# Group boundary of two attention phases reordered on three engines, and the start and weight loads of the phase before them rearranged

### What does this kernel compute?

```python
# x: (128, 64, 160); ctx: (128, 64, 256)
q, k, v = x @ Wq.T, ctx @ Wk.T, ctx @ Wv.T                  # 20 heads of 8
x = softmax(q k^T / sqrt(8)) v @ Wo.T + bo + x              # phase ip; its second, image part has no tokens
n = layer_norm(x, g1, b1)
x = x + softmax((n @ wq)(n @ wk)^T / 8) (n @ wv) @ wo + bo  # phase self, 20 heads of 64
n = layer_norm(x, g2, b2)
x = x + softmax((n @ wq)(ctx @ wk)^T / 8) (ctx @ wv) @ wo + bo   # phase cross
n = layer_norm(x, g3, b3)
a, gate = split(n @ w1 + b1)
x = (a * gelu(gate)) @ w2 + b2 + x                          # phase ff
```

### Which lines change?

Four parts.

1. In `self` and `cross`, PE's step 0 now does all transposes of rows and context first, then the score, then the projections; the transpose of the fourth quad's probabilities comes after the keys. The rows' second part goes to the bank `turned` in place of `proj[1]`, and the context's second half to `proj[1]` in place of half of the `out` bank. The wait of `times_values` on the context's low parts goes. DVE takes all low parts ahead of the maximum and the shift.
2. In `ip`, the identity is loaded first and has a semaphore of its own; the context is loaded ahead of x; the wait for all other plain loads moves to the first users (POOL's masking, PE's first value projection) and is dropped ahead of DVE's program.
3. The splitter of `ip`'s own weights has four staging tiles in place of two.
4. The 24 pieces of `self`'s weights were split at two a step in groups 0 (6 pieces), 1 (10) and 15 (8) of `ip`. Now they are split at one a step, five a group, in groups 1 to 5, and DVE does its part ahead of `add_up`. ACT's and DVE's programs have six groups written out ahead of the loop, where they had two.

```diff
@@ -71,11 +71,11 @@
     return not (isinstance(g, int) and g < 0)
 
 
-def over_groups(engine, body):
-
-    body(0, True, False, True)
-    body(1, True, True, True)
-    with engine.Fori(2, GROUPS - 1) as g:
+def over_groups(engine, body, unrolled=2):
+
+    for g in range(unrolled):
+        body(g, True, g > 0, True)
+    with engine.Fori(unrolled, GROUPS - 1) as g:
         body(g, True, True, True)
     body(GROUPS - 1, True, True, False)
     body(GROUPS, False, True, False)
...
@@ -130,34 +130,36 @@
 
     TIMES = [(0, s) for s in range(4, UNITS)] + [(g, s) for g in (1, GROUPS - 1) for s in range(UNITS)]
 
-    def __init__(self, nc, ctx, tag, loads, jobs):
-        self.loads, self.jobs, self.first = loads, jobs, loads.jobs
-        self.stage = [ctx.enter_context(nc.sbuf_tensor(f"{tag}_stage{i}", [P, PIECE], F32)) for i in range(2)]
+    def __init__(self, nc, ctx, tag, loads, jobs, depth=2, times=TIMES):
+        self.loads, self.jobs, self.first, self.depth, self.times = loads, jobs, loads.jobs, depth, times
+        self.stage = [ctx.enter_context(nc.sbuf_tensor(f"{tag}_stage{i}", [P, PIECE], F32)) for i in range(depth)]
         self.arrived = []
         for n in range(len(jobs)):
-            loads.arrivals[n % 2] += 16
-            self.arrived.append(loads.arrivals[n % 2])
+            loads.arrivals[n % depth] += 16
+            self.arrived.append(loads.arrivals[n % depth])
         loads.jobs += len(jobs)
-        assert len(jobs) < len(self.TIMES)
+        assert len(jobs) < len(times)
 
     def load(self, act, n):
         if n < len(self.jobs):
             source, hi, lo = self.jobs[n]
-            if n >= 2:
-                act.wait_ge(self.loads.split, self.first + n - 1)
-            act.dma_start(self.stage[n % 2][:, 0:source.shape[1]], source).then_inc(self.loads.staged[n % 2], 16)
+            if n >= self.depth:
+                act.wait_ge(self.loads.split, self.first + n - self.depth + 1)
+            act.dma_start(self.stage[n % self.depth][:, 0:source.shape[1]], source)\
+               .then_inc(self.loads.staged[n % self.depth], 16)
 
     def round_hi(self, act, n):
         if n == 0:
-            self.load(act, 0)
-        self.load(act, n + 1)
+            for first in range(self.depth - 1):
+                self.load(act, first)
+        self.load(act, n + self.depth - 1)
         source, hi, lo = self.jobs[n]
-        act.wait_ge(self.loads.staged[n % 2], self.arrived[n])
-        act.activation(hi, self.stage[n % 2][:, 0:source.shape[1]], ACT.Copy).then_inc(self.loads.rounded, 1)
+        act.wait_ge(self.loads.staged[n % self.depth], self.arrived[n])
+        act.activation(hi, self.stage[n % self.depth][:, 0:source.shape[1]], ACT.Copy).then_inc(self.loads.rounded, 1)
 
     def rest_lo(self, dve, n):
         source, hi, lo = self.jobs[n]
-        stage, w = self.stage[n % 2], source.shape[1]
+        stage, w = self.stage[n % self.depth], source.shape[1]
         dve.wait_ge(self.loads.rounded, self.first + n + 1)
         if lo is None:
             for r in (REM, 3 * REM):
@@ -169,8 +171,8 @@
 
     def at(self, body, step, split, behind=0):
 
-        if isinstance(body, int) and (body, step) in self.TIMES:
-            n = self.TIMES.index((body, step)) - behind
+        if isinstance(body, int) and (body, step) in self.times:
+            n = self.times.index((body, step)) - behind
             if 0 <= n < len(self.jobs):
                 split(n)
 
@@ -494,7 +496,8 @@
             c_turned = sem("c_turned")
             c_rounded = sem("c_rounded")
             c_split = sem("c_split")
-            c_bank = [sm.y[:], sm.out[:, 0, :]]
+            c_bank = [sm.y[:], sm.proj[1][:]]
+        x_bank = [sm.proj[0], sm.turned]
 
 
 
...
@@ -630,21 +633,19 @@
                     one = front if x >= 1 else tail
                     splitter.at(g, s, lambda n: splitter.rest_lo(dve, n), behind=1)
                     if s == 0 and front:
-                        ln.rest_lo(dve, sm.proj, g, 0)
+                        for part in range(2):
+                            ln.rest_lo(dve, x_bank, g, part)
                     if s == 6 and tail:
                         ln.add(dve, sm.y, g - 1, 1)
                         ln.add(dve, sm.y, g - 1, 2)
-                    if not late and one:
-                        sm.maximum(dve, *before(g, x, 1))
-                    if s == 0 and front:
-                        ln.rest_lo(dve, sm.proj, g, 1)
-                    if not late and one:
-                        sm.shift(dve, *before(g, x, 1))
                     if s == 0 and front and cross:
                         for c in range(2):
                             dve.wait_ge(c_rounded, 2 * g + c + 1)
                             dve.tensor_tensor(c_lo[:, c, :], c_bank[c], c_hi[:, c, :].bitcast(F32),
                                               ALU.subtract).then_inc(c_split, 1)
+                    if not late and one:
+                        sm.maximum(dve, *before(g, x, 1))
+                        sm.shift(dve, *before(g, x, 1))
                     if late and one:
                         sm.add_up(dve, *before(g, x, 1))
                         sm.invert(dve, *before(g, x, 1))
@@ -681,6 +682,8 @@
                 if u == 0:
                     if cross:
                         pe.wait_ge(c_split, 2 * g + 2)
+                    elif g > 0:
+                        pe.wait_ge(v_in, g * UNITS)
                 else:
                     pe.wait_ge(v_in, g * UNITS + u)
                 if cross:
@@ -732,8 +735,6 @@
                 pe.wait_ge(v_in, g * UNITS + v_needed[w])
                 if g * QUADS + w > 0:
                     pe.wait_ge(o_in, 2 * (g * QUADS + w))
-                if cross and w == 2:
-                    pe.wait_ge(c_split, 2 * min(g + 2, GROUPS))
                 for z in range(2):
                     for k in range(4):
                         r, t = divmod(k, 2)
@@ -764,15 +765,15 @@
                     if part == 0:
                         pe.wait_ge(k_in, g * UNITS)
                     else:
-                        pe.wait_ge(v_in, g * UNITS)
-                ln.transpose(pe, identity, sm.proj, g, part)
+                        pe.wait_ge(sm.copied, 2 * (g * QUADS - 2))
+                ln.transpose(pe, identity, x_bank, g, part)
 
             def turn_context(g, c):
                 pe.wait_ge(c_arrived, 16 * (g + 1))
                 if c == 0:
                     pe.wait_ge(ln.added, TILES * (g + ln.done - 1))
                 elif g > 0:
-                    pe.wait_ge(o_in, 2 * (g * QUADS - 3))
+                    pe.wait_ge(v_in, g * UNITS)
                 for t in range(TILES):
                     last = pe.transpose(c_bank[c][:, t * P:(t + 1) * P], c_x[:, t, c * P:(c + 1) * P], identity[:])
                 last.then_inc(c_turned, 1)
@@ -782,7 +783,11 @@
                     x, late = divmod(s, 2)
                     one, two, three = (front if x >= n else tail for n in (1, 2, 3))
                     if s == 0 and front:
-                        turn(g, 0)
+                        for part in range(2):
+                            turn(g, part)
+                        if cross:
+                            for c in range(2):
+                                turn_context(g, c)
                     if s > 0 and front:
                         project_queries(g, s)
                     if s == 4 and g == 1:
@@ -792,19 +797,12 @@
                     if not late and one:
                         score(*before(g, x, 1))
                     if s == 0 and front:
-                        turn(g, 1)
-                        if cross:
-                            turn_context(g, 0)
-                            turn_context(g, 1)
-                    if s == 0 and two:
-                        sm.transpose(pe, identity, *before(g, x, 2), 0)
-                    if s == 0 and front:
                         project_queries(g, s)
                     if not late and three:
                         times_values(*before(g, x, 3))
                     if front:
                         project_keys(g, s)
-                    if s > 0 and two:
+                    if two:
                         sm.transpose(pe, identity, *before(g, x, 2), late)
                     if s == 5 and tail:
                         project_out(g - 1, 1)
@@ -991,12 +989,12 @@
         wv_sb = sb("wv", [P, 2, DIM])
         wo_sb = sb("wo", [P, 2, DIM])
         mask_sb = sb("mask", [P, 4])
-        plain = [(identity[:], eye), (mask_sb[:], mask), (ln.bias[:], row(bo)),
+        plain = [(mask_sb[:], mask), (ln.bias[:], row(bo)),
                  (wv_sb[:], wv.rearrange("(c p) n -> p c n", p=P)), (wo_sb[:], wo.rearrange("(c p) n -> p c n", p=P))] + early
         loads.plain += 16 * len(plain)
         loaded = loads.plain
-        own = Splitter(nc, ctx, tag + "_own", loads, weights.jobs)
-        splitter = Splitter(nc, ctx, tag, loads, following.jobs)
```

(38 more changed lines are left out.)

### Where does the old version spend its time?

One profiled execution on the slowest core, in us unless ns is written; L12 is line 12 of the kernel. 1 busy time (PEld: TensorE's weight loads), 2 busy tenths in 40 slices (PEclk: granted clock), 3 DMA queues, 4 the chain that ended last, 5 costly groups with the idle time before them and its releaser, 6 DMA issues. The chain is left out here.

```text
span 2849.9 us, 91820 instructions
## 1 busy us (share of the span) xinstructions
PE 2701.5 (95%) x39168; PEld 2268.0 (80%) x39168; DVE 1405.0 (49%) x2289; ACT 1484.7 (52%) x2638; POOL 824.8 (29%) x584
## 2 busy tenths in 40 slices
PE   6899999899999999999979999999999999999999
PEld 4677777678888888888867888888888888877888
DVE  4777878554444444444525333433333433334554
ACT  4565766456555655565535445555555545542222
POOL 2343444222223222222212222222222222223443
PEclk8899999899999999999999999999999999999999
DMA  2211121210000000000111000001000010001211
GB/s 77 65 45 55 56 61 52 62 43 16 16 17 29 16 16 21 25 16 16 37 55 32 23 23 23 23 28 32 23 23 23 23 30 23 16 11 48 70 56 51
DMA packets 132908, 97.95 MB, mean 34 GB/s; under 512 B 5088, under 2 KB 132576, under 8 KB 132576
## 3 DMA queue, kind: packets, MB, share of 16 engines
q1 hardware_dynamic: 123936, 82.97, 10.2%
q10 hardware_dynamic: 8640, 9.70, 1.2%
HBM read 71.69 MB, written 20.97 MB: 33 GB/s over the span
## 5 line engine op out<-in xcount | busy, mean ns | idle before, releaser
L272 POOL TENSOR_TENSOR cross_sm_e<-cross_sm_e,cross_sm_inverse 128x1024 f32<-128x1024 f32 x80 | 152.5, 1906 | 850.4 <-DVE cross_sm_inverse L255 850.4
L272 POOL TENSOR_TENSOR self_sm_e<-self_sm_e,self_sm_inverse 128x1024 f32<-128x1024 f32 x80 | 152.6, 1907 | 658.7 <-DVE self_sm_inverse L255 658.7
L248 DVE TENSOR_REDUCE cross_sm_total<-cross_sm_e 128x16 f32<-128x1024 f32 x80 | 97.6, 1220 | 271.5 <-ACT cross_sm_e L259 271.4
L591 ACT ACTIVATE cross_outs<-cross_sm_out 128x512 f32<-128x512 f32 x160 | 88.8, 596 | 201.6 <-PE cross_sm_out L745 177.2
L757 PE MATMUL self_sm_y<-self_wo,self_outs 128*128 128x160 f32 x1280 | 186.4, 301 | 4.2 <-DVE ln_xo L453 3.5
L757 PE MATMUL cross_sm_y<-cross_wo,cross_outs 128*128 128x160 f32 x1280 | 186.5, 301 | 2.2 <-DVE ln_xo L453 1.5
L757 PEld LDWEIGHTS self_sm_y<-self_wo,self_outs 128*128 128x128 f32 x1280 | 180.6, 191 | 9.6 <-issue 4.9
L757 PEld LDWEIGHTS cross_sm_y<-cross_wo,cross_outs 128*128 128x128 f32 x1280 | 181.0, 191 | 7.0 <-issue 2.2
L231 DVE TENSOR_REDUCE cross_sm_top<-cross_sm_scores 128x16 f32<-128x1024 f32 x80 | 97.8, 1223 | 177.6 <-PE cross_sm_scores L724 177.5
L248 DVE TENSOR_REDUCE self_sm_total<-self_sm_e 128x16 f32<-128x1024 f32 x80 | 97.5, 1219 | 167.4 <-ACT self_sm_e L259 167.4
L591 ACT ACTIVATE self_outs<-self_sm_out 128x512 f32<-128x512 f32 x160 | 88.8, 596 | 172.5 <-PE self_sm_out L745 148.8
(11 more groups left out here) (202 smaller groups left out, 7346.1 us busy)
## 6 DMA issues: line engine op xcount, KB each, us to landing
x<-ln_xo SPq DMA_DIRECT2D x48, 320.0 KB, 2.5
ln_x<-x SPq DMA_DIRECT2D x48, 320.0 KB, 3.5
ln_xr<-x SPq DMA_DIRECT2D x48, 320.0 KB, 3.2
ip_c_x<-in_ctx SPq DMA_DIRECT2D x16, 512.0 KB, 5.8
cross_c_x<-in_ctx SPq DMA_DIRECT2D x16, 512.0 KB, 4.0
ip_x<-in_x SPq DMA_DIRECT2D x16, 320.0 KB, 4.3
ln_xr<-in_x SPq DMA_DIRECT2D x16, 320.0 KB, 3.8
out<-ln_xo SPq DMA_DIRECT2D x16, 320.0 KB, 2.4
```

The costliest lines, as they stand in the source:

```text
L248: dve.tensor_reduce(self.total[:], self.e[w % 3][:], axis=AX.X, op=ALU.add).then_inc(self.summed, 1)
L272: pool.tensor_tensor(e, e, self.inverse[:].rearrange("p r q -> p (r q)").unsqueeze(2).broadcast_to([P, 16, 64]), ALU.mult).then_inc(self.n ...
L591: act.activation(outs[:, 2 * w + z, :].rearrange("p (k b i) -> p k b i", k=4, b=2), sm.out[:, :, z * 256:(z + 1) * 256].rearrange("p b (k ...
```

### How fast was the old version?

| | |
|---|---|
| time, median of 3 runs | 2844.88 us (2841.98 to 2848.4) |
| the profiled execution | 2851.72 us, span 2849.9 us |
| mean granted TensorE clock, as a share of full speed | 0.979 |
| PE busy (matmul) | 2701.5 us, 95% of the span |
| PE weight load, overlapped | 2268.0 us, 80% |
| DVE busy | 1405.0 us, 49% |
| ACT busy | 1484.7 us, 52% |
| POOL busy | 824.8 us, 29% |

### What did the forecast say?

PE, busy for 95% of the span, was taken to bound the kernel. Cross 28, self 8, start 5 and weight pieces 5 us sum to 46 us off 2844.9: about 2799 us, range 2782 to 2817.

### Did it help?

The edit saved 2.6% of the run time.

The changed kernel takes 2770.86 us (median of 4 runs, 2768.78 to 2773.58), beside 2845.86 us for the kernel before in the same session. The ratio is 0.9738, 95% interval 0.9721 to 0.9755: 75 us, where 46 were forecast. The time lies under the whole range.

What follows compares the result with a forecast made beforehand.

Steps and rivals of the forecast that it cites:

- The term for the start: Start of ip: PE's waits of 10.2 and 4.1 us shrink, the first projection starts earlier; 5 us.
- Cross: forecast 28 us: In cross, PE's 15 waits for the context's low parts, 29.2 us in all, nearly vanish; 28 us back.
- Self: forecast 8 us: In self, PE's 7.9 us wait for the second low part, behind the maximum, goes; 8 us with small neighbours.
- Weight pieces: forecast 5 us net: In ip, pieces leave group 1 and the little-busy last group for groups 2 to 5, where DVE is fairly full; 5 us net.
- The strongest way to the slower side: At 30 boundaries waits only move behind ACT's roundings and value copy (48 us), pieces cost 10 more: 2856 us; slower 0.03.

### Why the direction was right and the size was wrong

The main cause of the measured 2.6% is the boundary of groups in self and cross: the place where one group of 512 tokens passes to the next, and where PE stood waiting for DVE's subtractions. With that part of the change alone the kernel came to 0.9834 of the time before (0.9818 to 0.985), which is 47 us of 2845.9. The weight pieces' new times alone came to 0.9933 (0.9916 to 0.995), 19 us. The new start alone came to 1.0005 (0.9994 to 1.0016). Boundary and weight pieces together came to 0.976, the whole to 0.9738. So the direction was no luck: the wait that the prediction named as the largest was the largest gain. Two terms of its sum were too small, cross by 12 us and the weight pieces by 14; with them its 46 us become 72, beside 75 measured. The term for the start was not borne out.

**Cross: forecast 28 us, measured 40. The mechanism was right, the term too small.** The prediction said that PE's 15 waits of 1.94 us for the context's low parts would go, since they stood on DVE behind a maximum and a shift of 1.2 us each. They went: a usual group takes 65.8 us in place of 67.8. What it left out is the clock: it put the half-clock time behind the waits at nothing. Before, the granted clock fell to 1.2 GHz, half of 2.4, right behind some of those waits: PE waits until 1666.98 us, and from 1667.2 on a stretch of 3.4 us has half the clock. The kernel before, the wait and then the stretch (columns: stretch, its us, busy us of PE, weight load, DVE, ACT and POOL, granted clock, share of the DMA engines, GB/s):

```profile
1665.00:1667.00 2.00, 0.06 (x4) 0.05 (x3) 1.84 (x3) 0.60 (x1) 0.00 (x0) 1.00 0.72 216
1667.20:1670.60 3.40, 3.40 (x68) 2.97 (x60) 0.00 (x0) 1.08 (x2) 0.00 (x0) 0.50 0.04 10
```

The same came in every third group, 204.8 us apart (1872.0, 2076.8, 2281.6, 2486.4), and such a group took 69.3 us in place of 67.8. A sixth stretch stands behind the first boundary's wait (1530.6). In the clock's record the half-clock stretches in cross sum to 41.0 us before and to 20.5 after, so these six are the difference. Half of that difference is lost work: 29.2 us of waits and 10.2 us of clock make 39.4, and the phase fell by 39.7. The run that only put DVE's low parts first tests this sum: its waits fell by 20.1 us (29.2 to 9.1), its half-clock time to the same 20.5, which gives 30.3; cross fell from 1115.9 to 1085.6 us, 30.3. It kept PE's order and banks, and a wait of 0.6 us at each boundary, and no half clock followed. So the half clock hung on the longer wait and not on PE's order.

The Trainium skill, page "TensorE: Matmul & The Clock Gate", section "HAM oscillation — how this bites in real kernels", tells of a kernel in which PE waits for data at every tile and starts the next one at the low clock each time. The traces agree that a wait for data brings the low clock, but here waits of 1.94 us were enough, and only some paid: behind five of the steady groups' waits came a half-clock stretch, at 1.5 us each.

**Which half of the boundary did it.** DVE's order alone gave 0.9861 (0.9845 to 0.9878), 40 of the 47 us. PE's order and the moved banks together are worth the rest, in cross 9.6 us (1085.6 to 1076.0): with the score still between the two transposes of the rows, the low parts came 0.6 us too late at each boundary.

**Self: forecast 8 us, measured 6 to 10.** The wait of 7.9 us for the second low part is gone. The phase fell by 10.5 us between the traces of the two kernels, all of it idle time of PE; in the traces of one later session it took 940.7 and 941.7 us with the old order and 934.9 with the new one. There 5.8 us of idle time without a named releaser came up with the new order, and why is open.

**Weight pieces: forecast 5 us net, measured 19. This step failed.** The prediction priced the pieces (the next phase's weights, rounded between the steps of ip) by how busy PE and DVE are in the groups that lose and gain them. That was not what cost. Two pieces in one step, on two staging tiles, made ACT stand at the second piece for its transfer and for DVE's subtraction of an earlier one: 37.5 us in all, and 10.3 with the new times alone. The copy of the probabilities that PE needs stands behind the pieces in ACT's program: PE's wait for that copy, 25.0 us over the span before, is 11.3 with the new times alone, and its longest falls from 4.6 to 0.9 us. Counted from one group's first transposes to the next one's, the two longest groups took 38.5 and 40.6 us before and 27.3 and 29.2 in the changed kernel. The five after them give 8.8 us back (27.6, 27.6, 30.4, 30.5, 30.3 before, 31.2, 31.4, 30.4, 31.2, 31.0 after), and the stretch from the last group's transposes to the next phase falls from 65.0 to 54.3. That the crowding and not the place costs is shown by the run with two pieces a step in groups 0 to 2: the time stayed (0.9986, 0.9973 to 1.0), the end of ip gained 6.9 us and the group that took its pieces became 11.0 us longer. One piece a step and DVE's part ahead of `add_up` were not tried apart.

The clock has a share here too, for which the prediction had nothing: in ip the half-clock stretches sum to 65.9 us before (49.1 and 54.9 in two other traces with the same ip), 32.2 with the new times alone and 26.9 in the changed kernel. Between the kernel before and the one with the new times alone, PE's idle time in ip fell by 8.8 us and its busy time by 12.6, at an equal number of instructions but one. The idle time fell by less than the 13.7 us of the one wait because others grew, such as the one for DVE's shift (0.7 to 4.0 us). Three kernels in which ip is as before had it at 522 to 528 us, so single traces of ip scatter by 6 us, and how the 19 us divide between waits and clock is known only roughly.

**Start: forecast 5 us, not shown.** The first projection starts 4.1 us earlier (18.78 to 14.68), near the 5 forecast. Alone it changed nothing. On top of the other two parts it may be worth 6 us (0.976 to 0.9738), but the intervals overlap, and half of the difference between the two traces lies in self, which the start does not touch. In the run with the start alone, the fourth group's first transposes still came 4 to 7 us earlier than in three kernels with the old start and the same ip (113.3 beside 117.2, 117.9 and 120.2), but those of the ninth group did not come earlier than in all of them (263.1 beside 260.1, 260.6 and 266.6). What eats it is open; it may be the context's load ahead of x in each group, which was not tried by itself.

**The strongest way to the slower side** was that the waits would only move behind ACT's four roundings. They did not: at the boundary of cross that was looked at, the changed kernel's PE has no wait at all; ACT's four roundings end at 1680.3 us, and PE is busy with transposes and score until 1680.5.

The range, 2782 to 2817, was too narrow because three terms were summed from waits that PE shows by name and the fourth was taken from how busy the engines are, with nothing for the clock and nothing for waits of another engine that stand ahead of PE's.

### What carries over to other kernels?

On an engine that works in order, put what the bottleneck engine needs next (here a 0.69 us subtraction) ahead of long work that is wanted later (a maximum and a shift of 1.2 us each); here that swap alone was worth 1.4%. When side work such as weight rounding is spread over a loop, read how long its engine stands for each piece, not how busy the engine is, and leave time between two pieces for the transfer. When a PE wait is priced, look whether a half-clock stretch follows it, and add half of that stretch as far as PE is busy in it.

### What did the runs show of the hardware?

Waits of PE that recur with the groups can bring the clock down in a pattern: in cross, with waits of 1.94 us, one boundary in three was followed by a half-clock stretch of 3.4 us, and three groups (67.7, 67.8 and 69.3 us) made up the 204.8 us between two such stretches. The pattern is not strict: in the kernel with the new start alone, one such distance was 273.1 us, four groups. With waits of 0.6 us (one trace) or none (three traces) the steady groups had no such stretch. Why one boundary pays and the next does not is not shown.
